# Causal attention on one core: row maxima of the later queries read from paired PSUM banks

### What does this kernel compute?

```python
# q, k: (2, 16, 1024, 40), v: (2, 16, 1024, 8); each head's q and k are 8 content and 32 rotary columns
scale = 1.0 / jnp.sqrt(jnp.float32(q.shape[-1]))
scores = jnp.einsum('bhqd,bhkd->bhqk', q, k) * scale
causal = jnp.tril(jnp.ones((Tx, Tx), dtype=bool))
scores = jnp.where(causal[None, None], scores, jnp.float32(-jnp.inf))
attn = jax.nn.softmax(scores, axis=-1)
out = jnp.einsum('bhqk,bhkd->bhqd', attn, v)
out = out.transpose(0, 2, 1, 3).reshape(Bx, Tx, N_HEAD * HEAD_DIM)
return out @ W_o
```

### What was edited?

For the later queries one masked pass reads the two banks of a row tile together (up to 1024 columns), in place of an unmasked and a masked pass. The maximum matmuls get four banks, two pairs for the later queries. Scores and transposed maxima take turns in two banks, by the order of their use (`score_banks`); in each slot the copy of a transposed maximum is issued ahead of the exponentials. The mask grows to 1024 columns, one of three buffers of the rotary sums goes, and the load of the experts' second weights is issued later in the last unit.

```diff
 
 
 
+def score_banks(banks):
+
+
+    order = [(0, 1, m) for m in range((LEAD - 2) // KT)]
+    for u in range(UNITS):
+        for s in range(ITEMS):
+            for k in range(SLOTS):
+                order += [(u, 0, before(s // HG, s % HG) + kt) for kt in SCORES[s // HG][k]]
+                _, _, m, nxt = plan(s, k)
+                if m is not None and not (nxt and u == UNITS - 1):
+                    order.append((u + nxt, 1, m))
+    place = {use: i % banks for i, use in enumerate(order)}
+    older = {use: order[i - banks] if i >= banks else None for i, use in enumerate(order)}
+    return place, older
+
+
 PRODUCTS = {(q // 2, 3 * (q % 2)): q for q in range(8)}
 QUADS = sum(WORK)
 
...
         rev = part(TB * E).rearrange("p (t e) -> p t e", e=E)
         token = part(2 * TB).rearrange("p (k t o) -> p k t o", k=2, o=1)
 
-        bank = [ctx.enter_context(nc.psum_tensor(f"bank{i}", [P, CH], F32)) for i in range(8)]
-        MX, ST = bank[0:2], bank[2:5]
-        PV, MT, WK = bank[5], bank[6], bank[7]
+        pairs = [ctx.enter_context(nc.psum_tensor(f"pair{i}", [P, 2 * CH], F32)) for i in range(4)]
+        bank = [pairs[i // 2][:, CH * (i % 2):CH * (i % 2) + CH] for i in range(8)]
+        MX, ST = (bank[0], bank[1], bank[4], bank[5]), (bank[6], bank[2])
+        MX2 = pairs[0], pairs[2]
+        PV, WK = bank[3], bank[7]
+        place, older = score_banks(len(ST))
 
         GB, UB, XB, YB, HB = bank[0:2], bank[2:4], bank[4], bank[5], bank[6]
 
...
         def pv_before(u):
             return QUADS * u - 2 * KT if u > 0 else 0
 
+        def score_bank(u, n):
+            return ST[place[u, 0, n]]
+
+        def turn_bank(u, m):
+            return ST[place[u, 1, m]]
+
+        def wait_older(eng, use):
+
+            if older[use] is None:
+                return
+            u, turned, n = older[use]
+            if turned:
+                eng.wait_ge(mrow_ok, 8 * u + n + 1)
+            else:
+                eng.wait_ge(exp_done, PER_UNIT * u + n + 1)
+
         @block.sync
         def _(sp):
 
...
                         for e in range(E):
                             sp.dma_start(gu_in[:, GU * e:GU * e + GU], gate_up[:, GU * e:GU * e + GU])\
                               .then_inc(ld_gu[e], 16)
-                    if (u, s) == (UNITS - 1, 1):
+                    if (u, s) == (UNITS - 1, 6):
 
                         sp.wait_ge(wk_free, 8 * UNITS)
-                        sp.wait_ge(s_ready, 4 * UNITS)
+                        sp.wait_ge(mx_read, PER_UNIT * UNITS)
                         sp.dma_start(dw[:, :], down).then_inc(ld_dw, 16)
                     if (u, s) == (UNITS - 1, 6):
 
...
             def rotary_sum(v, i):
 
                 pool.wait_ge(wk_free, 8 * v + 2 * i + 2)
-                pool.tensor_tensor(out=t1[:, i % 3, :], in0=t1[:, i % 3, :], in1=t2[:, :],
+                pool.tensor_tensor(out=t1[:, i % 2, :], in0=t1[:, i % 2, :], in1=t2[:, :],
                                    op=ALU.add).then_inc(s_ready, 1)
 
             def rotary_low(v, i):
 
                 a, c = i // 2, i % 2
                 pool.wait_ge(h_ready, 4 * v + i + 1)
-                pool.tensor_tensor(out=rot[a][1][:, CH * c:CH * c + CH], in0=t1[:, i % 3, :],
+                pool.tensor_tensor(out=rot[a][1][:, CH * c:CH * c + CH], in0=t1[:, i % 2, :],
                                    in1=rot[a][0][:, CH * c:CH * c + CH].bitcast(F32),
                                    op=ALU.subtract).then_inc(l_ready, 1)
 
...
 
                     for j in range(HG):
                         act.wait_ge(ld_stk[(v - 1) % 2][j], 96 * ((v + 1) // 2))
-                act.activation(rot[a][0][:, CH * c:CH * c + CH], t1[:, i % 3, :], ACT.Copy).then_inc(h_ready, 1)
+                act.activation(rot[a][0][:, CH * c:CH * c + CH], t1[:, i % 2, :], ACT.Copy).then_inc(h_ready, 1)
 
             def content_high(i):
 
...
                 act.wait_ge(mt_done, 8 * v + m + 1)
 
                 wait(act, ld_m[(m - 2) % HG], 32 * v + 16 * (m // HG) + (16 if m % HG >= 2 else 0))
-                act.activation(mrow[:, m % 2, :], MT[0:KT, 0:P], ACT.Copy, scale=-1.0).then_inc(mrow_ok, 1)
+                act.activation(mrow[:, m % 2, :], turn_bank(v, m)[0:KT, 0:P], ACT.Copy, scale=-1.0).then_inc(mrow_ok, 1)
 
             def max_row(v, m):
 
...
                     act.wait_ge(pv_done, (pv_before(u) - KT if c == 0 else pv_before(u)) + kt + 1)
 
                 act.activation(probs[c][:, j, p_off(c, kt):p_off(c, kt) + width],
-                               ST[(before(c, j) + kt) % len(ST)][:, at:at + width], ACT.Exp,
+                               score_bank(u, before(c, j) + kt)[:, at:at + width], ACT.Exp,
                                scale=SCALE).then_inc(exp_done, 1)
 
             def pv_copy(v, c):
...
 
                         pv_copy(u - 1, 1)
                     for k in range(SLOTS):
+                        at, k0 = divmod(SLOTS * s + k - 1, SLOTS)
+                        if at >= 0 or u > 0:
+                            _, _, m, nxt = plan(at, k0)
+                            if m is not None and not (nxt and last):
+                                max_copy(u + 1 if nxt else u, m)
                         for kt in SCORES[c][k]:
                             weigh(u, c, j, kt)
-
-                        for ago in (2, 1):
-                            at, k0 = divmod(SLOTS * s + k - ago, SLOTS)
-                            if at < 0 and u == 0:
-                                continue
+                        at, k0 = divmod(SLOTS * s + k - 2, SLOTS)
+                        if at >= 0 or u > 0:
                             _, _, m, nxt = plan(at, k0)
                             if m is not None and not (nxt and last):
-                                if ago == 2:
-                                    max_row(u + 1 if nxt else u, m)
-                                else:
-                                    max_copy(u + 1 if nxt else u, m)
+                                max_row(u + 1 if nxt else u, m)
                         if (s, k) == (6, 2) and u < UNITS - 2:
                             high_weights(u + 2)
                         i = {(1, 3): 0, (2, 3): 1, (3, 3): 2, (4, 2): 3}.get((s, k))
...
 
                 i, k = q // 2, q % 2
                 c = i % 2
-                dst, tab_r = ((t1[:, i % 3, :], cos), (t2[:, :], sin))[k]
+                dst, tab_r = ((t1[:, i % 2, :], cos), (t2[:, :], sin))[k]
                 dve.wait_ge(wk_full, 8 * v + q + 1)
                 if k == 0:
 
-                    wait(dve, l_ready, 4 * v + (0, -2, -1, 1)[i])
+                    wait(dve, l_ready, 4 * v + i - 1)
                 else:
                     wait(dve, s_ready, 4 * v + i)
                 dve.tensor_tensor(out=dst, in0=src[:, :], in1=tab_r[:, CH * c:CH * c + CH],
...
             for i in range(4):
                 content_low(i)
 
-            dve.wait_ge(vsd, NT)
+            dve.wait_ge(conl, 8)
             dve.memset(PV[:, :], 0.0).then_inc(ks_ones, 1)
 
             def row_max(u, m, k):
...
                 count = PER_UNIT * u + n
                 t, whole = (k // 2, k % 2 == 0) if c else (k, False)
                 width = P * (t + 1)
+                if whole:
+                    return
                 dve.wait_ge(mx_done, count + 1)
-                if k == 0:
+                if k == c:
 
                     wait(dve, mt_done, 8 * u + m - 3)
-                if whole:
-                    dve.tensor_reduce(m4[:, j, t:t + 1], MX[n % len(MX)][:, :], X, ALU.max).then_inc(mx_read, 1)
-                    return
                 if c:
-                    dve.wait_ge(mx_read, count)
-                at = MX[n % len(MX)][:, 0:width]
-                dve.tensor_tensor_reduce(at, at, mask[:, CH - width:CH], 1.0, m4[:, j, t:t + 1] if c else NEG,
-                                         ALU.add, ALU.max, m4[:, j, t:t + 1]).then_inc(mx_read, 1)
+                    width += CH
+                    at = MX2[n // 2 % 2][:, 0:width]
+                else:
+                    at = MX[n % len(MX)][:, 0:width]
+                dve.tensor_tensor_reduce(at, at, mask[:, 2 * CH - width:2 * CH], 1.0, NEG,
+                                         ALU.add, ALU.max, m4[:, j, t:t + 1]).then_inc(mx_read, 1 + c)
 
             def normalise(v, c):
 
...
                 c, j = m // HG, m % HG
                 wait(pe, mx_read, PER_UNIT * u + before(c, j) + WORK[c])
 
-                wait(pe, mrow_ok, 8 * u + m)
-                pe.transpose(MT[0:KT, 0:P], m4[:, j, :], ident[:, :]).then_inc(mt_done, 1)
+                wait_older(pe, (u, 1, m))
+                pe.transpose(turn_bank(u, m)[0:KT, 0:P], m4[:, j, :], ident[:, :]).then_inc(mt_done, 1)
 
             def score(u, c, j, kt):
 
...
                 if kt == 0:
                     pe.wait_ge(ld_m[j], 32 * u + 16 * (c + 1))
 
-                wait(pe, exp_done, PER_UNIT * u + n + 1 - len(ST))
+                wait_older(pe, (u, 0, n))
```

(12 more changed lines are left out.)

### What did one profiled run look like?

One profiled execution on the slowest core, in us unless ns is written; L12 is line 12 of the kernel. 1 busy time (PEld: TensorE's weight loads), 2 busy tenths in 40 slices (PEclk: granted clock), 3 DMA queues, 4 the chain that ended last, 5 costly groups with the idle time before them and its releaser, 6 DMA issues.

```text
span 587.1 us, 10179 instructions
## 1 busy us (share of the span) xinstructions
PE 503.0 (86%) x2770; PEld 309.8 (53%) x2770; DVE 378.7 (65%) x1104; ACT 305.5 (52%) x754; POOL 250.8 (43%) x426
## 2 busy tenths in 40 slices
PE   2999689699999999999798699999988999279990
PEld 1556344334645545545445353543427889279990
DVE  7351598468778778788577569978812767125563
ACT  2723246535846737648535553674845665136650
POOL 7342055246346354354253225477310334764451
PEclk9975599899999999999999799999977999779996
DMA  5069917997626608518606421656412000153123
GB/s 169 18 162 281 316 31 180 161 108 165 133 49 145 142 21 203 110 44 188 140 20 161 100 56 29 145 154 263 113 42 75 21 26 30 52 149 104 34 71 119
DMA packets 55095, 66.47 MB, mean 113 GB/s; under 512 B 20768, under 2 KB 39200, under 8 KB 54912
## 3 DMA queue, kind: packets, MB, share of 16 engines
q1 hardware_dynamic: 52032, 60.54, 43.6%
q0 software_dynamic: 2496, 5.13, 2.6%
q10 hardware_dynamic: 512, 0.13, 0.1%
HBM read 23.04 MB, written 16.95 MB: 68 GB/s over the span
## 4 chain that ended last, share of the span: by engine, by line
PE 59%; DVE 12%; DMA 11%; issue 8%; ACT 4%; POOL 4%; SPq 3%; ACTq 0%; DVEq 0%; POOLq 0%
PE bank L1392 11%; PE bank L1427 10%; PE bank L1413 8%; PE bank L1624 5%; DMA stack<-mrow 4%; PE bank L1320 4%; DVE m L1004 4%; POOL slot_x L640 3%; DVE bank L1009 3%; PE bank L1616 2%; PE bank L1324 2%; PE bank L1603 1%; DMA slot_x<-xe,slot_i 1%; DMA stack<-content 1%; PE bank L1436 1%
## 5 line engine op out<-in xcount | busy, mean ns | idle before, releaser
L783 ACT ACTIVATE probs<-bank 128x512 f32<-128x512 f32 (+3 forms) x384 | 171.4, 492 | 141.9 <-PE bank L1413 139.3
L1392 PE MATMUL bank<-stack 120*128 120x512 f32 (+2 forms) x384 | 151.6, 404 | 16.5 <-DVE m L1009 8.4
L1413 PE MATMUL bank<-stack 121*128 121x512 f32 (+2 forms) x384 | 150.7, 421 | 10.2 <-DMA stack<-mrow 7.5
L672 POOL TENSOR_SCALAR_AFFINE_SELECT probs<-probs 128x128 f32<-128x128 f32 x256 | 73.1, 298 | 140.7 <-ACT probs L783 138.3
L1392 PEld LDWEIGHTS bank<-stack 120*128 120x128 f32 x384 | 74.5, 195 | 98.6 <-DVE m L1009 42.4
L1004 DVE TENSOR_REDUCE m<-bank 128x1 f32<-128x512 f32 x128 | 88.1, 688 | 19.6 <-PE bank L1392 18.9
L1413 PEld LDWEIGHTS bank<-stack 121*128 121x128 f32 x384 | 71.1, 192 | 54.6 <-ACT probs L783 29.7
L1009 DVE CUSTOM_DVE_ANT_0 bank<-bank,mask 128x128 f32<-128x128 f32 (+3 forms) x128 | 62.3, 506 | 34.5 <-PE bank L1392 33.9
L1009 DVE CUSTOM_DVE_ANT_0 bank<-bank,mask,m 128x128 f32<-128x128 f32 (+3 forms) x128 | 71.1, 555 | 15.5 <-PE bank L1392 7.2
L1427 PE MATMUL bank<-probs,vals 128*9 128x512 f32 (+3 forms) x768 | 80.6, 500 | 0.1
L1242 DVE TENSOR_TENSOR hid<-bank,sg 128x352 f32<-128x352 f32 x46 | 24.1, 524 | 31.0 <-ACT sg L895 21.1
(11 more groups left out here) (170 smaller groups left out, 728.3 us busy)
## 6 DMA issues: line engine op xcount, KB each, us to landing
stack<-rot_kh SPq DMA_DIRECT2D x64, 128.0 KB, 2.4
stack<-rot_qh SPq DMA_DIRECT2D x64, 128.0 KB, 2.4
stack<-content SPq DMA_DIRECT2D x16, 384.0 KB
stack<-rot_kl SPq DMA_DIRECT2D x32, 128.0 KB, 2.4
content<-probs SPq DMA_DIRECT2D x8, 512.0 KB, 5.4
stack<-rot_ql SPq DMA_DIRECT2D x32, 128.0 KB, 2.6
slot_x<-mask SPq DMA_DIRECT2D x2, 1472.0 KB, 16.6
gu_in<-gate_up SPq DMA_DIRECT2D x8, 352.0 KB, 5.9
```

Source lines behind the costliest of these rows:

```text
L672: pool.affine_select(out=tri_p, in_=tri_p, compare_op=ALU.is_ge, fill=0.0, base=0, pattern=[[1, P]], channel_multiplier=-1).then_inc(maske ...
L783: act.activation(probs[c][:, j, p_off(c, kt):p_off(c, kt) + width], ST[(before(c, j) + kt) % len(ST)][:, at:at + width], ACT.Exp, scale=SC ...
L1392: pe.matmul(MX[n % len(MX)][:, 0:width], qs[p][0:QK, j, q0:q0 + P], ks[p][0:QK, j, k0:k0 + width], start=True, stop=True).then_inc(mx_done, 1)
L1413: pe.matmul(ST[n % len(ST)][:, 0:width], ks[p][0:QK + 1, j, P * kt:P * kt + P], qs[p][0:QK + 1, j, q0:q0 + width], start=True, stop=True). ...
```

### What were the times without the change?

| what | value |
|---|---|
| median of 3 runs | 591.43 us (591.23 to 593.39) |
| the profiled execution: time | 588.82 us |
| the profiled execution: span | 587.1 us |
| TensorE matmul / weight load busy | 503.0 / 309.8 us |
| VectorE busy | 378.7 us |
| ScalarE busy | 305.5 us |
| GpSimd busy | 250.8 us |
| mean granted TensorE clock | 0.919 of full |

### Did it help?

New time over old: 1.0357, so slower.

The kernel became slower: 613.0 us (611.64 to 613.77) against 591.3 us, ratio 1.0357 with an interval of 1.0316 to 1.0398. The profiled execution took 613.23 us, with a span of 611.5 us; VectorE's busy time fell from 378.7 to 361.3 us, TensorE's granted clock was 0.905 in the mean (0.919 before). Times here are medians of all runs and ratios are those of the runs in the fast state alone, so a ratio and the quotient of two medians can differ by up to 0.4%.

The account below looks back on a forecast made before the run. No engine alone was taken as full: TensorE stops for a free PSUM bank, more often VectorE's than ScalarE's. The sum was 591.4 - 20 + 15 = about 587 us, 8 times in 10 between 571 and 606.

Parts of the forecast that it names:

- VectorE's work: Later queries' maximum passes: 88.1 us of unmasked passes removed, 67 us added to masked passes, so VectorE saves 21 us.
- 20 us come back from the waits for VectorE: Maximum matmuls in the units: most of 60 us of weight-load waits for VectorE go, a third counted as lost time.
- 15 us lost to the waits for ScalarE: Scores in two shared banks: waits for ScalarE grow from 26.6 to about 70 us, a third of the growth lost.
- The strongest way to slower: Later queries' items: TensorE and ScalarE in lockstep, 0.04 us more for each of 384 scores, another 16 us, about 603 us.
- The rotary buffer and the later weight load: One rotary buffer lost and a weight load issued later: put at nothing.

### Why was the prediction wrong?

The prediction gave 587 us with a range of 571 to 606; the kernel took 613.0. Two of its terms failed: 20 us that it gave back for shorter waits for VectorE never came, and the loss at the score banks, put at 15 us, was 19 to 26 us. The main cause is the third score bank, given away: the kernel before with two score banks in place of three, and nothing else changed, took 613.5 us (ratio 1.0326, 1.0247 to 1.0406), against 613.0 us (1.0357) for the whole change. That the two times are so close is in part chance, as the four runs with two score banks spread from 606.8 to 616.7 us. Of the 3.9 us that the later queries lost in a unit, 3.0 us came with the bank alone and 0.9 us with the transposed maxima put into the same two banks.

**VectorE's work.** It said that 88 us of unmasked passes go and 67 us of longer masked passes come, 21 us less. The price of a column was right (the pass over 1024 columns took 1231 ns where 709 ns and 1.02 ns for each of 512 columns more give 1231), and VectorE's busy time fell by 17.4 us. The 67 us were read from the wrong passes, though. Those at 318 and 709 ns are masked passes of the earlier queries; those of the later ones, which started from the result of the unmasked pass, took longer (kernel before, 65 to 425 us):

```profile
L1009 DVE CUSTOM_DVE_ANT_0 bank<-bank,mask,m 128x512 f32<-128x512 f32 x32 | 24.1, 754 | 2.0
```

With 754 ns in place of 709 each pass grew by 0.48 us, 61 us in all. The durations of the passes then sum to 27 us less, of which the busy time shows 17.4. This slip had no part in the miss.

**20 us come back from the waits for VectorE.** This step failed. With four banks for the maxima and less work on VectorE, most of 60 us of waits of the weight loads of the maximum matmuls were to go, and a third of the 60 was taken off the time, as if the other waits did not depend on them. The waits of the maximum matmuls did fall to 15.8 us, but 15.5 us returned as waits of the transposed maxima, and the gain is not in the time. The ratio to the kernel before was 1.0432 with two shared score banks and two maxima banks, 1.0361 with four maxima banks and two passes, and 1.0357 with the wide pass: about 4 us together, inside the intervals. Three measurements bear on why. With two score banks alone, VectorE's part untouched, the waits for VectorE had already gone from 61.0 to 43.3 us (40.0 with the transposed maxima in the same two banks), because TensorE stood for ScalarE in the meantime: two waits of one in-order engine share the same slack, and a price read for each by itself can't be added. Even with three score banks the price was too high. A third bank for the maxima, with three banks shared by scores and transposed maxima, took the waits of the maximum matmuls from 59.6 to 31.6 us, but those of the transposed maxima rose by 14.8 us and those for ScalarE by 6.8 us, and the kernel gained 0.9%, about 5 us. And with the unmasked pass cut to 32 of 512 columns, 60 us less for VectorE, the kernel took 581.2 us (ratio 0.9805), 9 to 11.5 us less, more than 21 us less work could be expected to bring.

The Trainium skill, Perfetto Trace Analysis, section Optimizing Scalar/DVE Operations, says that grouping into larger operations can help if the engine is saturated. The trace agrees: VectorE was busy 15.16 us of 18.48 in the half of a unit that became slow, so it had idle time. With the wide pass of the changed kernel split into the two passes of before, that half took 22.38 us, as with the wide pass, and the kernel 613.7 us (ratio 1.0361).

**15 us lost to the waits for ScalarE.** The direction and the waits were right: 26.6 us were to become about 70, and became 80.6. The loss was mis-sized. The bank alone cost 19.3 us (3.26% of 591.7), and with the transposed maxima in the same two banks it was 25.6 us (4.32% of 591.7). The price of a third for each us of wait was not far off here: the bank alone added 52 us of waits over the whole span (29.7 to 81.9), and 19.3 us are 0.37 of them. With three banks for scores and transposed maxima together the kernel took 595.0 us (ratio 1.0055, 1.0022 to 1.0088), about 3 us more than before, so sharing too is cheap as long as there are three.

**The strongest way to slower** was named: a lockstep of TensorE and ScalarE in the items of the later queries, 603 us. This is what happened, and where: in the third unit these items took 22.38 us in place of 18.48, while those of the earlier queries took 22.75 in place of 22.55. The time named for it was too low, as it still held the 20 us from VectorE. Without that term its sum would have been 623 us, and without the term and the lockstep's extra 16 us, 606 us; the measured time lies between. The lockstep's price of 0.04 us a score was too low, and it was laid on all 384 scores, of which the later queries have 256: 3.9 us for the 32 scores of unit three are 0.12 us each.

**Why a bank more or less decides it there.** The later queries have eight scores in six slots, some slots two. A full exponential takes 0.60 us, and the chain shows score, exponential, score with 0.04 us between an exponential's end and the score in its bank. With two banks TensorE can be at most two scores ahead, with three at most three. Where its order puts a product with the values between scores (0.97 us for eight matmuls in the chain of the changed kernel), ScalarE finishes what it has and stands idle, with two banks 1.02 us and with three still 0.87 us in the same place. The difference comes behind it. With three banks the third full score after the product started 0.15 us into the exponential of the first; with two it started after that exponential had ended. Over the half of the later queries in unit three TensorE's weight loads then wait 9.4 us for ScalarE in place of 2.3, and ScalarE waits 4.2 us for scores in place of 2.2: each waits for the other in turn. That a bank decides it is shown by the runs with and without it; this account of single waits is read from one unit of the two traces. The Trainium skill, PSUM — Partial Sum Buffer, section PSUM bank collisions raise a hardware error, has the rule to guard PSUM with semaphores by bank and quadrant (32 partitions), or more simply by bank, and not by address. The kernel goes by bank, and a score of 256 columns therefore holds a bank as a score of 512 does. No run here divided a bank.

**The rotary buffer and the later weight load** were put at nothing. No run took them alone. Added together with the two further maxima banks to the kernel with two shared score banks, they took it from 1.0432 to 1.0361, so no loss of theirs is seen, and none can be excluded under the gain of the banks.

### What carries over to other kernels?

Count buffers on both sides of an in-order engine before taking one for the other: a third bank absorbed delays here that two banks could not, at 3.3% of the time, while one more for the other consumer, where three already served the scores, brought about 0.9%. A wait in a profile is not a saving: shorten the suspected work by much, as the pass over 32 of 512 columns does, and the time says what the work was worth, while the waits that remain (50.0 of 61.0 us here) say how little of them hung on its length. When two waits hold the same engine, do not add their prices; ask which one is left when the other is gone.

### What did the runs show of the hardware?

A masked maximum pass of VectorE over a region that spans two PSUM banks costs nearly the same per column as one within a bank: 831 ns at 640 columns and 1231 ns at 1024 give 1.04 ns for each column more, 318 ns at 128 and 709 ns at 512 within one bank give 1.02. A pass that starts from an earlier result took 45 ns more at 512 columns (754 against 709). A pass of VectorE over 32 columns of PSUM took 188 ns where 512 took 688.
